# The fourth conv chunk of a state-space layer computed by VectorE's tap sums instead of TensorE's diagonal matmuls

### What is the reference?

```python
xn = x * rsqrt(mean(x * x) + EPS) * norm_scale
proj = xn @ w_in                       # 256 -> 1160
gate, ssm_in = proj[..., :512], proj[..., 512:1024]
xp = pad(ssm_in, 3 tokens in front)
conv = conv_bias + sum(conv_weight[k] * xp[:, k:k + T, :] for k in range(4))
h = silu(conv)
...                                    # states: a decaying scan of B * dt * h, read with C
y = y * silu(gate)
y = y @ w_out
```

### Which lines change?

Chunk 3 is computed as the other three: ScalarE makes its first tap behind the copy out of PSUM, and VectorE does three multiply-adds at the end of the slot's conv work. The four matmuls, their diagonal matrices, their two semaphores and GpSimd's work for them go. The second half of the gate no longer waits for the SiLUs. Its place in the order of TensorE stays.

```diff
--- before.py
+++ after.py
@@ -41,7 +41,6 @@
 MH = DI // 64
 MP = DI // MH
 TAPS = 4
-CV = CH - 1
 PROJ = 2 * DI + MH + 2 * NS
 B0, DT0, C0 = 2 * DI, 2 * DI + NS, 2 * DI + NS + MH
 PROJ_PAD = C0 + P
@@ -136,8 +135,7 @@
             xnT_lo = eb("xnT_lo", [P, KD, MW], F32R)
             xn = eb("xn", [P, MT, D])
             convx = eb("convx", [P, CH, TAPS - 1 + MW])
-            cacc = eb("cacc", [P, CV, MW])
-            tap_squares = eb("tap_squares", [P, TAPS, CH - CV, P])
+            cacc = eb("cacc", [P, CH, MW])
         ss = sb("ss", [P, 2, H])
         rnk = sb("rnk", [P, H])
         s8q = sb("s8q", [P, H])
@@ -494,21 +490,9 @@
                     pe.wait_ge(m_convx, CH * g + c - 1)
                 feature_major(psum[:, 7 - c % 2, 0:MW], DI + c * P).then_inc(m_ssm, 1)
 
-            def convolve(g, c, bank):
-
-                if g == 0:
-                    pe.wait_ge(m_taps, 1)
-                pe.wait_ge(m_convx, CH * g + c + 1)
-                for k in range(TAPS):
-                    last = pe.matmul(psum[:, bank, MW:2 * MW], tap_squares[:, k, c - CV, :], convx[:, c, k:k + MW],
-                                     start=k == 0, stop=k == TAPS - 1)
-                last.then_inc(m_pconv, 1)
-
             def gate(g, t):
 
                 pe.wait_ge(m_convx, CH * g + CH - 1 + t)
-                if t:
-                    pe.wait_ge(m_silu, CH * (g + 1))
                 token_major(psum[:, 7 - t % 2, :], t, 0, DI).then_inc(m_gate, 1)
 
             def small_sums(n, b, t, full):
@@ -613,8 +597,6 @@
                     to_state(into, into // MT % 2, into % MT)
                 if half == 0:
                     conv_input(g, 0)
-                if half == 1:
-                    convolve(g, CH - 1, 6)
                 if of > NSTATE:
                     project_out(of - 1)
                 if half == 0:
@@ -630,7 +612,6 @@
             b_and_dt_tokens(0, 0)
             for c in range(CH):
                 conv_input(0, c)
-            convolve(0, CH - 1, 1)
             normed(1)
             pe.wait_ge(m_tri, 1)
             for s in SLOTS[:-1]:
@@ -674,9 +655,8 @@
                     act.wait_ge(m_hist, g + 1)
                 act.wait_ge(m_ssm, CH * g + c + 1)
                 act.activation(convx[:, c, TAPS - 1:], psum[:, 7 - c % 2, 0:MW], ACT.Copy).then_inc(m_convx, 1)
-                if c < CV:
-                    act.wait_ge(m_convx, CH * g + c + 1)
-                    act.activation(cacc[:, c, :], convx[:, c, 0:MW], ACT.Copy, scale=convw[:, 0, c:c + 1]).then_inc(m_tap, 1)
+                act.wait_ge(m_convx, CH * g + c + 1)
+                act.activation(cacc[:, c, :], convx[:, c, 0:MW], ACT.Copy, scale=convw[:, 0, c:c + 1]).then_inc(m_tap, 1)
 
             def scaled(g):
                 act.wait_ge(m_rms, g + 1)
@@ -705,11 +685,9 @@
                 act.activation(sgate[b][:, t, :], psum[:, 7 - t % 2, :], ACT.Silu).then_inc(m_sgate, 1)
 
             def convolved(g, b):
-                for c in range(CV):
-                    act.wait_ge(m_conv, (TAPS - 1) * (CV * g + c + 1))
+                for c in range(CH):
+                    act.wait_ge(m_conv, (TAPS - 1) * (CH * g + c + 1))
                     act.activation(hconv[b][:, c, :], cacc[:, c, :], ACT.Silu, bias=convb[:, c:c + 1]).then_inc(m_silu, 1)
-                act.wait_ge(m_pconv, g + 1)
-                act.activation(hconv[b][:, CV, :], psum[:, 6 if g else 1, MW:2 * MW], ACT.Silu, bias=convb[:, CV:CH]).then_inc(m_silu, 1)
 
             def small_decays(n, full):
 
@@ -837,7 +815,6 @@
             def history(g):
 
                 if g:
-                    ve.wait_ge(m_pconv, g)
                     ve.tensor_copy(convx[:, :, 0:TAPS - 1], convx[:, :, MW:MW + TAPS - 1]).then_inc(m_hist, 1)
                 else:
                     ve.memset(convx[:, :, 0:TAPS - 1], 0.0).then_inc(m_hist, 1)
@@ -852,9 +829,9 @@
                 acc = cacc[:, c, :]
                 for k in range(1, TAPS):
                     if k == 1:
-                        ve.wait_ge(m_tap, CV * g + c + 1)
+                        ve.wait_ge(m_tap, CH * g + c + 1)
                     else:
-                        ve.wait_ge(m_conv, (TAPS - 1) * (CV * g + c) + k - 1)
+                        ve.wait_ge(m_conv, (TAPS - 1) * (CH * g + c) + k - 1)
                     ve.scalar_tensor_tensor(acc, convx[:, c, k:k + MW], convw[:, k, c:c + 1], acc, ALU.mult, ALU.add).then_inc(m_conv, 1)
 
             def softplus_in(g, b):
@@ -1007,6 +984,7 @@
                 if half == 0:
                     conv(g, 0)
                 if half == 1:
+                    conv(g, 3)
                     if g + 2 < MG:
                         head_statistics(g + 2)
                         head_centre(g + 2)
@@ -1042,6 +1020,7 @@
             head_statistics(2)
             conv(0, 1)
             conv(0, 2)
+            conv(0, 3)
             head_centre(2)
             normed_lo(1)
             for s in SLOTS[:-1]:
@@ -1145,11 +1124,6 @@
             gp.wait_ge(m_setup, 1)
             head_factors(0)
             gp.wait_ge(squares_ld, 16)
-            gp.wait_ge(m_small_ld, 16)
-            for k in range(TAPS):
-                last = gp.tensor_tensor(tap_squares[:, k], ident.unsqueeze(1).broadcast_to([P, CH - CV, P]),
-                                        convw[:, k, CV:CH].unsqueeze(2).broadcast_to([P, CH - CV, P]), ALU.mult)
-            last.then_inc(m_taps, 1)
             head_factors(1)
             head_factors(2)
             for s in SLOTS[:-1]:
```

More of the change, by code:

```diff
@@ L272, in program @@
         m_conv = sem("m_conv")
-        m_taps = sem("m_taps")
-        m_pconv = sem("m_pconv")
         m_silu = sem("m_silu")
```

### What did one profiled run look like?

How to read it: one execution, slowest core, us unless ns; L and a number is a source line. 1 busy time by engine, 2 the same in 40 slices (tenths; PEclk the granted TensorE clock), 3 DMA queues, 4 the chain that set the end, 5 groups by cost and what they waited for, 6 DMA issues and landing times.

```text
span 403.7 us, 6518 instructions; the slowest of 8 cores (396.8 to 403.7 us)
## 1 busy us (share of the span) xinstructions
PE 358.2 (89%) x2346; PEld 299.9 (74%) x2346; DVE 286.2 (71%) x810; ACT 211.0 (52%) x468; POOL 177.3 (44%) x153
## 2 busy tenths in 40 slices
PE   7787779799996996899999899899899999899982
PEld 4575547568675874688898788788689899699872
DVE  3677867557868476669778766787768877865674
ACT  1578458167351121458678647335458668643340
POOL 2213564255385178164685503015366686402030
PEclk9989989899996599699999999999899999999995
DMA  7900006000000000400000340023000000000001
GB/s 174 309 4 1 0 2 208 0 2 0 2 0 0 2 1 0 190 31 2 2 2 19 121 167 15 1 71 149 2 0 2 2 1 22 2 1 15 0 2 65
DMA packets 4902, 16.02 MB, mean 40 GB/s; under 512 B 646, under 2 KB 2054, under 8 KB 4358
## 3 DMA queue, kind: packets, MB, share of 16 engines
q1 hardware_dynamic: 4870, 15.60, 11.5%
HBM read 14.29 MB, written 0.66 MB: 37 GB/s over the span
## 4 chain that ended last, share of the span: by engine, by line
PE 54%; DVE 22%; ACT 9%; issue 7%; POOL 4%; DMA 2%; SPq 1%; POOLq 0%; DVEq 0%; ACTq 0%
PE psum L1380 9%; PE psum L389 8%; PE psum L391 7%; PE psum L390 7%; PE psum L1367 4%; PE psum L1354 4%; DVE cacc L858 4%; PE psum L563 2%; DVE gg L1844 2%; ACT ggT_hi L1815 2%; DMA stage<-w_in 2%; PE psum L552 2%; DVE ggT_lo L1850 1%; PE psum L1312 1%; DVE Pm L1528 1%
## 5 line engine op out<-in xcount | busy, mean ns | idle before, releaser
L1445 ACT ACTIVATE Pm<-Pm,nb,s8q 128x256 f32<-128x256 f32 x80 | 47.1, 590 | 18.4 <-DVE nb L1533 18.4
L1380 PE MATMUL psum<-V,PT 128*128 128x64 f32 x320 | 37.7, 272 | 0.0
L1380 PEld LDWEIGHTS psum<-V,PT 128*128 128x128 f32 x320 | 37.1, 192 | 0.0
L1600 POOL TENSOR_TENSOR t<-t 128x512 f32<-128x512 f32 x11 | 14.2, 1289 | 42.8 <-DVE t L1293 42.8
L389 PE MATMUL psum<-hnT_hi,w_hi 128*128 128x384 f32 (+3 forms) x88 | 28.5, 324 | 2.4 <-DVE hnT_lo L1726 2.4
L858 DVE SCALAR_TENSOR_TENSOR cacc<-convx,msm,cacc 128x256 f32<-128x256 f32 x36 | 27.6, 770 | 3.5 <-ACT cacc L679 2.6
L1528 DVE CUSTOM_DVE_ANT_0 Pm<-psum,mask_sets 128x256 f32<-128x256 f32 x80 | 29.1, 420 | 0.0
L389 PE MATMUL psum<-wqkv_hi,hT_hi 128*128 128x512 f32 x64 | 28.6, 446 | 0.4 <-DVE kT_lo L1510 0.4
L1815 ACT ACTIVATE ggT_hi<-gg 128x384 fp32r<-128x384 f32 (+3 forms) x24 | 11.3, 471 | 32.0 <-DVE gg L1844 32.0
L441 PE MATMUL psum<-idle_data,ones 128*64 128x256 f32 x98 | 25.2, 413 | 2.6 <-DVE ones L1027 2.5
L390 PE MATMUL psum<-hnT_lo,w_hi 128*128 128x384 f32 (+3 forms) x88 | 27.2, 309 | 0.0
(11 more groups left out here) (243 smaller groups left out, 1151.2 us busy)
## 6 DMA issues: line engine op xcount, KB each, us to landing
stage<-wqkv SPq DMA_DIRECT2D x2, 1536.0 KB, 7.9
stage<-w SPq DMA_DIRECT2D x2, 1386.0 KB, 5.8
tab<-rot SPq DMA_DIRECT2D x2, 768.0 KB, 11.0
stage<-w SPq DMA_DIRECT2D x2, 768.0 KB, 7.5
stage<-w_in SPq DMA_DIRECT2D x2, 612.0 KB, 7.8
xin<-x_in SPq DMA_DIRECT2D x4, 256.0 KB, 10.0
stage<-wo SPq DMA_DIRECT2D x2, 512.0 KB, 9.2
stage<-w_out SPq DMA_DIRECT2D x1, 512.0 KB, 10.1
```

Of the source, the lines that this page charges most:

```text
L1380: last = pe.matmul(psum[:, 2, head * DH:(head + 1) * DH], PT[:, 4 * g + 2 * j + a2, s, :], V[:, s, head * DH:(head + 1) * DH], start=s == ...
L1445: last = act.activation(Pm[:, at, :, :], Pm[:, at, :, :], ACT.Exp, bias=nb[:, head:head + 1], scale=s8q[:, head:head + 1], accum_out=rs[:, ...
```

### What were the times without the change?

| What | Value |
|---|---|
| Median of 3 runs | 407.0 us (405.73 to 408.53) |
| Profiled execution | 405.52 us |
| Span of its slowest core, the one shown | 403.7 us (cores: 396.8 to 403.7) |
| TensorE matmul busy | 358.2 us (89%) |
| VectorE busy | 286.2 us (71%) |
| ScalarE busy | 211.0 us (52%) |
| GpSimd busy | 177.3 us (44%) |
| Line 503, matmuls with the diagonal taps | 32 rows of 378 ns (median), starting at 24.2 to 103.3 us: eight per group |
| Line 858, VectorE tap sums | 36, 485 ns (median), 466 to 4,856 ns, 27.6 us together |

### Faster or slower?

The edit cost 1.5% of the run time.

The changed kernel takes 412.67 and 414.84 us in its two comparable runs, against a median of 407.62 us for the kernel before; the ratio is 1.0148, with a 95% interval of 1.0091 to 1.0206. (Two further runs, at 436 and 438 us, had one die of four cores at a much lower clock, and are left out.) Timed once more beside other kernels, the same program took a median of 412.66 us, a ratio of 1.0139 (1.0032 to 1.0246). It is slower, by about 6 us.

A forecast was written before the change was run, and what follows sets the result against it. The conv path was taken to set the pace: VectorE's tap sums, ScalarE's SiLU, TensorE's transposes. Terms summed to +0.5 to +1.4 us, most likely +0.8, giving 407.8 us, range 404.8 to 410.8.

The forecast's parts named there:

- nearly all slack: State-space stage: eight matmuls per group leave TensorE beside VectorE work that ends later, so their 8 us bring almost nothing.
- the clock 1 to 2 us: TensorE's longer pause before group 3's transposes may lower its granted clock, adding 1 to 2 us; widens the range upward.
- The early gate: TensorE, group 2: the gate is done earlier, so transposes follow the last SiLU at 78.7 instead of 80.39; -1.4 us.
- The chain terms: State-space stage: delays and gains at head, groups 1 to 3 and tail sum to +0.5 to +1.4 us, likeliest +0.8.
- +1.2 us in the head: Group 0: 1.5 us more VectorE work delays the low half of the input the next projection needs; +1.2 us.
- +0.7 in group 1: Group 1: the weight copy and both gate SiLUs move back, and the next normalised input waits for them; about +0.7 us.
- -1.4 in group 2: Group 2: transposes follow the last SiLU at 78.7 us and the gate SiLUs end about 1.4 us earlier; -1.4 us.
- 0 to +0.9 in group 3: Group 3: SiLU ends near 109.4 us, where transposes were due anyway; VectorE's tail statistics move back, 0 to +0.9 us.
- Later stages shifting as a block: Stages behind the state-space stage should all move together by the same amount; no size of their own given.

### Why was the prediction wrong?

The prediction was 407.8 us, at most 410.8; the kernel takes about 413 us. The main cause of the outcome is TensorE's granted clock: without the tap matmuls it falls to half speed more often while the state-space stage runs. The mean clock between 20 and 120 us went from 0.97 to 0.87, which is some 20 us more at the half level (0.10 of 100 us, twice). With four idle matmuls per group put where the tap matmuls had stood, behind the wait that those had, and nothing else changed, the kernel takes 407.19 us (ratio 0.9996, 0.9955 to 1.0037) against 1.0148 and 1.0139 without them. That run was on another chip than the 1.0139; on the same chip, the tap matmuls run beside VectorE's sums with their result unread gave 408.46 us (1.001).

**The step that failed.** The prediction called the 8 us of removed matmuls "nearly all slack", time that costs nothing to remove, since they lay beside VectorE work that ended later, and gave the clock 1 to 2 us, at one place, as something that widens the range. The matmuls were indeed off the chain of waits. But they kept TensorE active, and the clock of what stands on the chain hangs on that. The runs with filler put this term at about 6 us (1.4 to 1.5% of 407 us) in place of 1 to 2. It did not sit at one place: all eight cores lost clock between 20 and 120 us.

The traces show where the time went. In the table are microseconds in the mean of the eight cores of each profiled run, up to the first scaled conv output (`xdt`), from there to the eighth and last, from there to the first softmax exponential of the layers behind (`Pm`), and from there to the end. The kernel's time is that of the slowest core, so the rows do not add up to it.

| Kernel | to the first `xdt` | first to eighth | to the first `Pm` | to the end |
|---|---|---|---|---|
| before | 30.9 | 91.0 | 43.8 | 235.5 |
| changed | 32.4 | 97.2 | 41.2 | 235.3 |
| changed, repeated | 32.4 | 97.3 | 41.0 | 235.9 |
| second half of the gate held behind the third SiLU | 32.5 | 94.3 | 42.2 | 235.4 |
| tap matmuls run as filler, result unread | 32.4 | 93.4 | 41.5 | 235.7 |
| four idle matmuls per group in their place | 32.3 | 92.8 | 41.5 | 235.5 |
| idle matmuls ahead of the transposes | 35.0 | 92.2 | 43.7 | 235.5 |

The loss is the second column: 6.2 us in the mean, and 10.4 us on the slowest core (91.84 on core 0 before, 102.27 on core 3 of the changed kernel). Idle matmuls in either place take 4 to 5 us of the mean away, and where the clock is full (0.98, core 4 of the kernel with the idle matmuls in place) the column is 90.69 us, as before (90.61). At the half level, matmuls of 128x256 on core 3 of the changed kernel start 0.21 us apart:

```profile
72.76 0.41 PE L387 MATMUL psum<-xnT_hi,win_lo 128*128 128x256 f32 x1
72.97 0.41 PE L385 MATMUL psum<-xnT_hi,win_hi 128*128 128x256 f32 x1
```

At the full level, on core 4 of the kernel before, the same matmuls start 0.12 us apart:

```profile
84.59 0.28 PE L391 MATMUL psum<-xnT_hi,win_lo 128*128 128x256 f32 x1
84.71 0.28 PE L389 MATMUL psum<-xnT_hi,win_hi 128*128 128x256 f32 x1
```

**The early gate: right in direction, mis-sized, and part of the loss.** The gate is the projection that stands ahead of the transposes of the conv outputs on TensorE. The prediction let the transposes of group 2 start sooner because the gate no longer waited for the SiLU, and took 1.4 us for it. That price came from core 0 of the kernel before, on which the gate ran at half clock (from 77.69 to 80.39, 2.7 us). On core 4 of the same run it ran at the full clock and took 1.5 us:

```profile
77.48 0.47 PE L389 MATMUL psum<-win_hi,xnT_hi 128*128 128x512 f32 x1 [2.88 <-ACT hconv L712]
...
78.95 0.60 PE L545 MATMUL psum<-squares_sb,hconv 128*128 128x128 f32 x4
```

With the clock held up by idle matmuls, the way on core 4 from the scaled conv output of the fourth tile to that of the fifth, the first of group 2, is 81.21 - 66.98 = 14.23 us, against 79.58 - 65.01 = 14.57 us before: a gain of 0.3 us, not 1.4. In the changed kernel it is 81.42 - 66.83 = 14.59 us, no gain at all: the gate's early end leaves TensorE idle for 4.31 us in one piece, the granted clock is 0.50 from 80.5 to 83.9 us, and the transposes take 1.01 us:

```profile
80.37 1.01 PE L529 MATMUL psum<-squares_sb,hconv 128*128 128x128 f32 x4 [4.31 <-ACT hconv L690]
81.31 2.76 PE L437 MATMUL psum<-idle_data,ones 128*64 128x256 f32 x6
84.00 0.66 PE L451 MATMUL psum<-squares_sb,xn 128*128 128x128 f32 x4
```

In the kernel with the idle matmuls in place the same transposes wait 2.60 us and take 0.63:

```profile
80.55 0.63 PE L529 MATMUL psum<-squares_sb,hconv 128*128 128x128 f32 x4 [2.60 <-ACT hconv L695]
```

Holding the gate's second half behind the third SiLU, with the same VectorE work, took 409.18 us (1.0045) and so gave back two thirds of the loss. Why it did is not shown: on five of the eight cores TensorE still had a pause of 4.25 us in one piece, now ahead of the held half.

**The chain terms: the sum close, by terms that miss on both sides.** The prediction summed +1.2 us in the head, +0.7 in group 1, -1.4 in group 2, 0 to +0.9 in group 3, together +0.5 to +1.4. The last of the eight scaled conv outputs shows the sum where the clock is alike (0.98 between 20 and 120 us on both). Core 4 of the kernel before:

```profile
30.84 0.69 DVE L895 TENSOR_TENSOR xdt<-psum,dt 128x512 f32<-128x512 f32 x1
...
108.67 0.69 DVE L895 TENSOR_TENSOR xdt<-psum,dt 128x512 f32<-128x512 f32 x1 [0.60 <-PE psum L545]
121.46 0.68 DVE L895 TENSOR_TENSOR xdt<-psum,dt 128x512 f32<-128x512 f32 x1
```

Core 4 of the changed kernel with idle matmuls in place:

```profile
32.36 0.68 DVE L877 TENSOR_TENSOR xdt<-psum,dt 128x512 f32<-128x512 f32 x1
...
110.93 0.68 DVE L877 TENSOR_TENSOR xdt<-psum,dt 128x512 f32<-128x512 f32 x1
123.06 0.68 DVE L877 TENSOR_TENSOR xdt<-psum,dt 128x512 f32<-128x512 f32 x1
```

That is +1.5 us at the first tile and +1.6 at the eighth. So VectorE's extra work costs this core 1.6 us by the end of the scan, nearly all of it in the head; by the same rows of the tiles between, group 1 adds 0.6 us, group 2 takes off 0.3 and group 3 adds nothing. The prediction's +1.2 and +0.7 were near, and its -1.4 was the term that missed. In the kernel's time the 1.6 us does not show: between 120 and 170 us the clock is 0.86 where it was 0.76 on this core (0.80 in the mean), and the way from the eighth scaled conv output to the first softmax exponential is 41.45 us instead of 45.03. The kernel before took 45.0 us there on the six cores with a clock of 0.76 and 40.1 and 40.4 us on the two with 0.90. With the head alone on VectorE the kernel takes 408.15 us (1.002, 0.9994 to 1.0047); that interval holds both the +1.2 us and nothing.

**Later stages shifting as a block** held for the layers behind the state-space stage: from their first softmax exponential to the end every kernel takes 235.3 to 235.9 us in the mean of the cores. It did not hold for the way there, 43.8 us before and 41.2 us in the changed kernel. This gave back 2.6 us that the prediction did not count on; without it the miss would have been larger.

The Trainium skill, in "TensorE: Matmul & The Clock Gate", section "Part 1: The HAM clock gate", says: "the default state is throttled, and activity releases the throttle." The runs agree: useless activity in the right place brought the mean clock back from 0.87 to 0.94 and the ratio from 1.014 to 1.000.

### What carries over to other kernels?

Work of TensorE that is off the chain of waits is not free to remove: look at the granted clock of the stretch, and at the pauses that the removal joins together, before calling it slack. Where TensorE must wait and has work left over, try that work late in the wait rather than all at its start: here it was 1% faster. Where it has none, a few idle matmuls inside the wait can pay, if they end before the wait does. Fifteen of them ahead of the first transposes took 6.67 us where the kernel before spends 2.78, delayed the chain by 2.6 us and left a gain of about 0.3%, inside the noise; four per group where the removed work had stood, 1.9 us, won 1.4%. Take a duration that enters the sum from a core whose clock was full there, not from the slowest core alone.

### What did the runs show of the hardware that was not expected?

The granted clock was at the half level for most of a stretch in which TensorE was busy for three quarters of the time and no pause was longer than 1.86 us: core 3 of the changed kernel, 30 to 40 us (its last longer pause, 2.17 us, ended at 26.00).

```profile
30.00:40.00 10.00, 7.49 (x30) 5.12 (x30) 5.11 (x20) 4.49 (x10) 2.76 (x3) 0.66 0.00 0
```

Cores that run the same instructions get different clocks: 0.83 to 0.91 between 20 and 120 us in one run of the changed kernel, with spans of 403.0 to 413.1 us. As the slowest of eight sets the time, such a spread costs more than the mean says: the mean span of the cores went from 401.3 to 406.2 us, the slowest from 403.7 to 413.1 (in the repeated run 406.6 and 411.1).

The way from the eighth scaled conv output to the first softmax exponential of the layers behind took 45.0 us on six cores of the kernel before, with a clock of 0.76, and 40.1 and 40.4 us on the two others, with 0.90. A change further ahead moved nearly all cores from the one case to the other: 40.5 to 42.8 us on every core of the changed kernel.
